# Router logits with the weights as the stationary operand in four column tiles, and the routing steps spread over later stretches

**Trace summary.** One profiled execution on the slowest core, in us unless ns is written; L12 is line 12 of the kernel. 1 busy time (PEld: TensorE's weight loads), 2 busy tenths in 40 slices (PEclk: granted clock), 3 DMA queues, 4 the chain that ended last, 5 costly groups with the idle time before them and its releaser, 6 DMA issues.

```text
span 614.9 us, 10970 instructions
## 1 busy us (share of the span) xinstructions
PE 524.6 (85%) x2868; PEld 311.6 (51%) x2869; DVE 345.0 (56%) x1040; ACT 239.4 (39%) x468; POOL 244.2 (40%) x218
## 2 busy tenths in 40 slices
PE   4746899998798977988689999479999999999990
PEld 3633245544354444433265555157676766767670
DVE  5875556777747757635556663225555555555550
ACT  0256888776647834654324111012222222222220
POOL 5353411120011533442114475605656547564644
PEclk9956999998969967988879999879999999999996
DMA  8903701110011211121054384225656547565634
GB/s 276 354 30 132 212 18 36 45 61 18 17 36 35 88 52 53 60 80 52 19 190 150 105 275 155 91 73 80 116 84 105 99 80 118 86 110 88 103 55 48
DMA packets 41685, 59.75 MB, mean 97 GB/s; under 512 B 6703, under 2 KB 32047, under 8 KB 41168
## 3 DMA queue, kind: packets, MB, share of 16 engines
q0 software_dynamic: 16256, 26.49, 21.2%
q1 hardware_dynamic: 25392, 32.82, 17.9%
HBM read 31.76 MB, written 29.52 MB: 100 GB/s over the span
## 4 chain that ended last, share of the span: by engine, by line
PE 67%; DVE 13%; DMA 7%; issue 5%; ACT 4%; POOL 2%; POOLq 1%; SPq 1%; DVEq 0%; ACTq 0%
PE bankS L955 13%; PE bankS L971 8%; PE bankV L866 7%; PE bankR L741 7%; PE bankS L1006 6%; PE bankQ L741 5%; DMA out<-VR,attn 5%; PE bankV L870 3%; PE bankS L841 2%; PE bankS L853 2%; PE bankR L748 1%; ACT attn L622 1%; PE bankS L1022 1%; PE bankD L944 1%; PE bankQ L962 1%
## 5 line engine op out<-in xcount | busy, mean ns | idle before, releaser
L530 POOL DMA_INDIRECT out<-VR,attn x72 | 111.1, 1544 | 101.2 <-DVE VR L1417 57.0
L955 PE MATMUL bankS<-experts,scores_in 128*128 x288 | 105.0, 498 | 2.1 <-issue 1.1
L473 POOL DMA_INDIRECT sorted_rows<-XR,route x64 | 63.3, 989 | 107.1 <-PE bankD L872 48.6
L622 ACT ACTIVATE attn<-bankS,bias 128x512 f32<-128x512 f32 x128 | 81.1, 680 | 24.3 <-PE bankS L841 24.2
L971 PE MATMUL bankS<-experts,scores_in 96*128 x288 | 74.3, 380 | 0.0
L866 PE MATMUL bankV<-attn,VS 128*32 128x512 f32 x256 | 69.0, 664 | 1.7 <-DVE OTT L1192 1.7
L955 PEld LDWEIGHTS bankS<-experts,scores_in 128*128 128x128 f32 x288 | 52.6, 193 | 34.2 <-issue 9.7
L868 PE MATMUL bankD<-attn,ON 128*32 128x512 f32 x256 | 68.9, 664 | 0.0
L705 ACT ACTIVATE scores_in<-bankS 128x192 f32<-128x192 f32 x72 | 23.8, 330 | 110.8 <-PE bankS L955 110.8
L409 POOL DMA_DIRECT2D x_in<-in_xT x13 | 9.6, 736 | 127.3 <-PE bankQ L741 126.3
L1402 DVE TENSOR_TENSOR scores_in<-scores_in,bankS 128x192 f32<-128x192 f32 x72 | 25.5, 354 | 52.5 <-ACT scores_in L705 52.1
(11 more groups left out here) (252 smaller groups left out, 916.9 us busy)
## 6 DMA issues: line engine op xcount, KB each, us to landing
VS<-sorted_rows SPq DMA_DIRECT2D x72, 130.0 KB, 2.9
x_cols<-X2T SPq DMA_DIRECT2D x16, 256.0 KB, 2.0
scores_in<-x_cols SPq DMA_DIRECT2D x16, 256.0 KB, 2.8
out<-X POOLq DMA_DIRECT2D x8, 512.0 KB, 4.1
x_in<-in_xT POOLq DMA_DIRECT2D x15, 256.0 KB, 3.5
experts<-in_wgu SPq DMA_DIRECT2D x2, 1536.0 KB, 9.1
X<-in_x SPq DMA_DIRECT2D x1, 2048.0 KB, 16.2
experts<-in_wd SPq DMA_DIRECT2D x2, 768.0 KB, 15.9
```

The costliest lines, as they stand in the source:

```text
L473: pool.indirect_dma_start(sorted_rows.rearrange("s p r -> (s p) r"), bass.IndirectOffsetOnAxis(ap=index, axis=0), rows, None, bounds_check ...
L530: pool.indirect_dma_start(out, bass.IndirectOffsetOnAxis(ap=dest[:, i:i + 1], axis=0), y_out[:, i % 4], None, bounds_check=B * N + SPARE - ...
L622: act.activation(Pb[:, u % 2, c, :], bankS[:, c % GH, :], ACT.Exp, bias=bias[:, b, GH * g + c:GH * g + c + 1] if c < GH else biasR[:, b, g ...
L955: last = pe.matmul(gate_bank(k)[:, 0:2 * F], x_col[:, k, c * P:(c + 1) * P], rhs, start=(c == 0), stop=(c == KC - 1))
```

**Old kernel.**

| what | value |
|---|---|
| time, median of 3 | 616.65 us |
| the profiled execution's own time | 616.69 us |
| its span | 614.9 us |
| mean granted clock of TensorE | 0.907 of full |
| busy: TensorE / VectorE / ScalarE / GpSimd | 524.6 / 345.0 / 239.4 / 244.2 us |
| attention, 90 to 320 us: TensorE waiting for VectorE's normalised rows | 27.3 us in 8 waits, the longest 7.3 us, three of 4.1 to 4.4 us |
| granted clock in 130 to 180, 180 to 230, 246 to 298, 298 to 320 us | 0.83, 0.90, 0.84, 0.77 |
| granted clock in 320 to 385 us (shared expert) and TensorE busy | 1.00, 64.7 of 65 us |
| 385 to 404 us | TensorE waits 10.2 us for the first tile of sorted rows |
| 420 to 600 us (routed experts): TensorE busy, clock | 177.9 of 180 us, 1.00 |
| VectorE waiting for the output projection before it adds the residual | 38.3 us in 14 waits |

**Computes.**

```python
x = x + cross_attention(layernorm(x), ctx)        # 16 heads of 16, 154 keys
h = layernorm(x)                                  # 4096 x 256 ("x2")
logits = h @ W_gate_router                        # 4096 x 8
scores = sigmoid(logits)
_, sel = top_k(scores + expert_bias, 2)
w = take(scores, sel); w = w / (w.sum(-1) + 1e-20)
shared = (silu(h @ Wg_s) * (h @ Wu_s)) @ Wd_s
out = shared + for each token: sum over its two experts of w * ffn_expert(h)
x = x + out
```

**Modification.** The router weights are padded from 8 to 32 columns and become the stationary operand; the x2 columns of two pieces (four blocks of 128 tokens) are the moving operand, and the four blocks write the four 32-partition column tiles of one PSUM bank. VectorE copies the bank (128 x 128) once for two pieces. At the end of a part TensorE turns two such copies back to token rows, and ScalarE takes the exponentials from PSUM. The routing of a part begins one pair of units later, and its VectorE steps stand in five places instead of three; the normalisation of the two weights has left `counted` for `weights`. The logits of the last two pieces wait for both pieces, and the routing of the third and the fourth part stands later among the shared expert's quads.

```diff
@@ -110,7 +110,7 @@
         own_sb = sb("own_sb", [P, GH])
         wq_sb = sb("wq_sb", [P, KC, D])
         wp_sb = sb("wp_sb", [P, KC, D])
-        wr_sb = sb("wr_sb", [P, KC, E])
+        wr_sb = sb("wr_sb", [P, KC, 32])
         bp_sb = sb("bp_sb", [P, D])
         gb = sb("gb", [P, 2, HD])
         hmean = sb("hmean", [P, KC, 2, H])
@@ -119,7 +119,7 @@
 
         X1 = sb("X1", [P, TILES, D])
         XR = sb("XR", [P, TILES, ROW])
-        LG = sb("LG", [P, TILES, E])
+        LGT = sb("LGT", [P, PP // 2, P])
         X2T = sb("X2T", [P, 2, TT * D])
         experts = sb("experts", [P, KC * E * 2 * F + FC * E * D])
         attn = sb("attn", [P, 2 * CH * QH + 3 * G * QH // 2])
@@ -646,7 +647,9 @@
             def logit_exps(c):
                 if c >= 1:
                     act.wait_ge(r_tot, c)
-                act.activation(ex, LG[:, PT * c:PT * c + PT, :], ACT.Exp, scale=-1.0).then_inc(r_exp, 1)
+                act.wait_ge(lt_ready, c + 1)
+                rows = (bankR if c < PARTS - 1 else bankD)[:, 0:PT * 32].rearrange("p (t e) -> p t e", e=32)
+                act.activation(ex, rows[:, :, 0:E], ACT.Exp, scale=-1.0).then_inc(r_exp, 1)
 
             for n in range(NB):
                 for g in range(G):
@@ -662,6 +665,9 @@
                         exps(u, (4,))
                         if m >= 0:
                             out_columns(m)
+                        c, step = divmod(m, PP)
+                        if c >= 1 and step == 0:
+                            logit_exps(c - 1)
                         if pc < PIECES:
                             square(pc)
                     else:
@@ -672,10 +678,6 @@
                             high(pc)
                         else:
                             exps(u, (1,))
-                        c, step = divmod(u // 2 - 6, PP)
-                        if c >= 0 and step == 0:
-                            act.wait_ge(o_done, PP * c + PP)
-                            logit_exps(c)
                         exps(u, (2, 3, 4))
                         if pc < PIECES:
                             columns_out(pc)
@@ -723,10 +725,9 @@
                 act.wait_ge(l_xt, k + 1)
                 act.wait_ge(x2t_st[k], 16 * (LATE // 2))
                 act.activation(X2T[:, k, :], late_bank[k], ACT.Copy).then_inc(l_xs, 1)
-            act.wait_ge(o_done, LATE)
-            act.wait_ge(l_done, len(late))
+            shared(1)
             logit_exps(PARTS - 1)
-            for a in range(1, QUADS):
+            for a in range(2, QUADS):
                 shared(a)
             columns(0)
             quads(act, SLOTS, ffn("e", SLOTS))
@@ -877,8 +878,19 @@
                 pe.wait_ge(pv_norm, G * n + G)
                 return times_two(bank, D, lambda t, k: OTT[:, (2 * n + k) % 3, 256 * (m % 2) + t * P:256 * (m % 2) + (t + 1) * P], wp_sb)
 
-            def logits(bank, columns):
-                return times_two(bank, E, lambda t, k: columns[:, (t * KC + k) * P:(t * KC + k + 1) * P], wr_sb)
+            def logits(bank):
+
+                for k in range(KC):
+                    for j in range(2 * TT):
+                        last = pe.matmul(bank[32 * j:32 * j + 32, 0:P], wr_sb[:, k, :], X2T[:, j // TT, ((j % TT) * KC + k) * P:((j % TT) * KC + k + 1) * P],
+                                         start=(k == 0), stop=(k == KC - 1))
+                return last
+
+            def logit_rows(bank):
+
+                for i in range(PP // 2):
+                    last = pe.transpose(bank[:, i * P:(i + 1) * P], LGT[:, i, :], id32[:, :])
+                last.then_inc(lt_ready, 1)
 
             def turned_out(m):
                 pe.wait_ge(x2_ready, m + 1)
@@ -895,10 +907,14 @@
             def routed_out(m):
 
                 pe.wait_ge(x2t_sb, m + 1)
-                c, step = divmod(m - PP - 1, PP)
-                if c >= 0 and step == 0:
-                    counts(c, bankR)
-                logits(bankR, X2T[:, m % 2]).then_inc(lg_ready, 1)
+                c, step = divmod(m, PP)
+                if m % 2 == 1:
+                    logits(bankR).then_inc(lg_ready, 1)
+                elif c >= 1 and step == 0:
+                    pe.wait_ge(o_done, 2 * c)
+                    logit_rows(bankR)
+                elif c >= 1:
+                    counts(c - 1, bankR)
 
             for n in range(NB):
                 for g in range(G):
@@ -918,11 +934,15 @@
                     else:
                         m = 2 * n - 2 + g // 2
                         if m >= 0:
-                            if m >= 1:
-                                pe.wait_ge(o_done, m)
-                            c, step = divmod(u // 2 - 8, PP)
-                            if c >= 0 and step == 0:
-                                pe.wait_ge(r_based, c + 1)
+                            c, step = divmod(m - 1, PP)
+                            if m % 2 == 0:
+                                pe.wait_ge(o_done, m // 2)
+                            else:
+                                pe.wait_ge(x2t_sb, m)
+                                if c >= 1 and step == 0:
+                                    pe.wait_ge(r_exp, c)
+                                if c >= 1 and step == 2:
+                                    pe.wait_ge(r_based, c)
                             out_project(m, bankR).then_inc(y_ready, 1)
                         if pc < PIECES:
                             turned_queries(pc)
@@ -991,7 +1011,6 @@
                 return four
 
             pe.wait_ge(ws_in, 16 * 2)
-            pe.wait_ge(r_based, 3)
 
             def shared_up(a, c):
 
@@ -1034,12 +1053,14 @@
             for k, m in enumerate(late):
                 pe.wait_ge(l_x2, k + 1)
                 turn_two(late_bank[k], XR[:, TT * m:TT * m + TT]).then_inc(l_xt, 1)
-            for k, m in enumerate(late):
-                pe.wait_ge(l_xs, k + 1)
-                logits(late_bank[k], X2T[:, k]).then_inc(l_lg, 1)
+            pe.wait_ge(l_xs, 2)
+            logits(late_bank[0]).then_inc(l_lg, 1)
+            pe.wait_ge(o_done, LATE // 2)
+            counts(2, bankR)
             shared(1)
+            pe.wait_ge(l_done, 1)
+            logit_rows(late_bank[1])
             shared(2)
-            pe.wait_ge(l_done, len(late))
             counts(3, late_bank[0])
             for a in range(3, QUADS):
                 shared(a)
@@ -1214,8 +1235,8 @@
                 last.then_inc(x2_ready, 1)
 
             def out_logits(m):
-                dve.wait_ge(lg_ready, m + 1)
-                dve.tensor_copy(LG[:, TT * m:TT * m + TT, :], bankR[:, 0:TT * E].rearrange("p (t e) -> p t e", e=E)).then_inc(o_done, 1)
+                dve.wait_ge(lg_ready, m // 2 + 1)
+                dve.tensor_copy(LGT[:, (m // 2) % 2, :], bankR[:, 0:P]).then_inc(o_done, 1)
 
             tile_of = lambda a: a.unsqueeze(2).to_broadcast([P, PT, E])
             of_e = lambda a: a.unsqueeze(1).to_broadcast([P, PT, E])
@@ -1229,13 +1250,16 @@
                 link(dve.reciprocal(sc, ex))
                 link(dve.tensor_tensor(sbias, sc, of_e(ebias), ALU.add))
 
-            def chosen(k):
-
-                oh = (oh1, oh2)[k]
+            def best(k):
+
                 link(dve.tensor_reduce(small[:, 1], sbias, AX, ALU.max))
                 link(dve.tensor_tensor(cand, sbias, tile_of(small[:, 1]), ALU.is_equal))
                 link(dve.tensor_tensor(cand, cand, of_e(rev), ALU.mult))
                 link(dve.tensor_reduce(small[:, 2 + k], cand, AX, ALU.max))
+
+            def taken(k):
+
+                oh = (oh1, oh2)[k]
                 link(dve.tensor_tensor(oh, cand, tile_of(small[:, 2 + k]), ALU.is_equal))
                 link(dve.tensor_tensor(cand, oh, sc, ALU.mult))
                 link(dve.tensor_reduce(small[:, 4 + k], cand, AX, ALU.add))
@@ -1253,7 +1277,10 @@
                 if c >= 1:
                     dve.wait_ge(r_sum, c)
                 dve.tensor_copy(total, a_[:, PT - 1, :]).then_inc(r_tot, 1)
-                link(dve.tensor_tensor(slot, a_, oh1, ALU.subtract))
+
+            def weights():
+
+                link(dve.tensor_tensor(slot, cum_b, oh1, ALU.subtract))
                 link(dve.tensor_tensor(slot, slot, oh2, ALU.subtract))
                 link(dve.tensor_tensor(small[:, 6], small[:, 4], small[:, 5], ALU.add))
                 link(dve.tensor_scalar(small[:, 6], small[:, 6], 1e-20, None, ALU.add))
@@ -1291,31 +1318,35 @@
                             norm(u - 2)
                         if pc < PIECES:
                             spreads(pc, 0)
-                        if m >= 0:
+                        if m >= 0 and m % 2 == 1:
                             out_logits(m)
-                        c, step = divmod(u // 2 - 8, PP)
-                        if c >= 0 and step == 0:
+                        c, step = divmod(m - PP, PP)
+                        if c >= 0 and step == 1:
+                            taken(0)
+                            best(1)
```

(35 more changed lines are left out.)

**Forecast.** Through the attention, to about 313 us, TensorE was taken to set the pace, with VectorE close behind. The terms summed as 616.65 - 7 - 6 - 2 + 2 = about 604 us, range 594 to 612 us.

**Effect.** Run time went down by 3.4%.

The changed kernel took 595.71 us (594.1 to 596.34, 4 runs) against 616.88 us for the kernel before in the same measurement: a ratio of 0.9658, interval 0.9635 to 0.968, so 21.2 us faster. The forecast was 604 us.

The account below looks back on a forecast made before the run.

Parts of the forecast that it names:

- The router's work: Router matmuls and loads keep TensorE busy for 20.2 us; with column tiles 6 to 11 us remain, 9 to 14 us go.
- How much of it counts: Of the 9 to 14 us of TensorE work removed, 7 us counted; part would only lengthen waits for VectorE.
- The lumps of VectorE's routing: In the attention, 10 small instructions leave the large lump, about 2.3 us a lump; with the other lumps 6 us gained.
- The clock: Behind the 4.43 us wait, eight projection matmuls took 3.62 us, half speed; shorter stops keep the clock higher: 2 us gained.
- The fourth part's routing: Behind the second shared quad, VectorE holds 28 small instructions before its total; TensorE waits about 2 us, a loss.
- The other side: Shared expert's quads stop repeatedly for delayed routing, the clock falls, costing over 15 us; time ends at 619 us; slower 0.06.

**Why the time fell by more than was forecast.**

The main cause is that TensorE has less to do in the attention and fewer long stops there (six waits over 2 us before, two after), and that its clock holds better. In that stage, which is all of the gain, 12.0 us of router matmuls go, 12.4 us come from unchanged instructions that run at a mean clock of 0.96 instead of 0.87, and 2.5 us are idle time: 26.9 us, of which 6 us are given back elsewhere. With the routing moved alone the kernel took 605.41 us, with the logits in column tiles alone 607.4 us, against 616.75 us before and 595.71 us with both.

- **The router's work.** The forecast was that 9 to 14 us of TensorE work would go, the eight matmuls for a pair of pieces costing 0.5 to 1.2 us. Right: the kernel's router work fell from 20.19 to 7.28 us, and a pair at full clock takes 0.64 us against about 1 us for each single piece before.
- **How much of it counts.** Only 7 us of it were counted, since the rest would lengthen waits for VectorE. That not all of it counts was right: between the kernel with only the routing moved and the one with both changes, router work in the attention fell from 16.85 to 6.26 us, 10.6 us, and idle time rose from 23.5 to 28.8 us, 5.3 us. The waits that grew were others than forecast. Those for VectorE's rows went from 13.5 to 12.5 us, those for ScalarE's exponentials from 4.1 to 6.4 us, and several small ones appeared.
- **The lumps of VectorE's routing.** The second choice, the counts and the weights were one lump of 4.5 us, of which 2.3 us would leave, and all lumps together would give 6 us. Right as a mechanism: the lump became 2.2 us, and one wait of 4.43 us behind it went. With only the routing moved, idle time in the attention fell by 7.7 us. With both changes the waits for VectorE's rows fell by 14.8 us, but idle time in all by only 2.5 us, as other waits came: one of 4.7 us for ScalarE's exponentials. The two terms of 7 and 6 us, 13 us together, stand against 12.0 us of router work and 2.5 us of idle time; that these sums lie so close is partly luck: the waits for rows fell by more than twice the 6 us, and waits that were not forecast took most of it back.
- **The clock: the step that failed, by its size.** Shorter stops were to give back 2 us. Unchanged instructions gave back 12.4 us of busy time in the attention. The forecast priced one place, the projection behind a wait of 4.43 us, which took 3.62 us instead of the 1.89 us of full speed; there the router's matmuls behind it ran at full speed again, in 1.04 us. Behind another wait, of 4.19 us, half speed went on through the router (1.86 us) and the weighted values of the next unit (1.07 us a row instead of 0.62), and other such stretches stand further on. The clock's records hold only full and half speed, so the mean clocks of 0.87 and 0.96 put TensorE at half speed for some 60 of the attention's 230.8 us before and some 16 of its 203.9 us after (an estimate). In the kernel before, with only matmuls of no use put into five waits, the time fell from 616.75 to 606.69 us and the clock in the attention rose from 0.87 to 0.95, with some 17 us of added work (ten repeats of 1.74 us). The Trainium skill, "TensorE: Matmul & The Clock Gate", section "Why this matters for your kernels", warns that idle gaps between bursts of matmuls bring the half rate back. The trace agrees for the wait of 4.19 us: the projection behind it took 3.62 us, and 1.89 us once the wait was filled. Not each half-speed stretch stands behind a long wait, as the last section shows.
- **The fourth part's routing.** TensorE was to lose about 2 us waiting for its total, behind 28 small instructions of VectorE. In the shared expert it lost 2.7 us, but the total itself came in time (the trace has 26 instructions up to it); VectorE's products of the shared expert came late behind the routing and the weights, and TensorE waited 1.65 us in one place. In addition it waited 1.5 us for the x2 columns ahead of the shared expert. Together 4.2 us against the 2 us forecast.
- **The other side.** A stop-and-go shared expert with a falling clock did not occur: that stage's clock was 1.00 in both kernels.

Both halves of the change give clock back: busy time in the attention fell by 9.5 us with the routing alone, where TensorE does the same matmuls, and by 17.9 us with the logits alone, some 6 us more than the router's 12 us. Whether in the second the missing router matmuls themselves or the shorter waits for rows (21.5 instead of 27.3 us) kept the clock was not separated.

**What to carry to other kernels.**

Where TensorE sets the pace and its clock is below full in a stage, price each long stop at the stop plus the half-speed stretch behind it, read to its end from the matmuls' lengths, and do so for every such stop and not for one. Small instructions of another engine that feed it are best split over places where that engine waits anyway. A cheap test of what the clock holds is to fill the stops with matmuls of no use: if the time falls although work was added, the stops cost more than their length.

**What was not expected of the hardware.**

Half speed also began with no long stop just ahead of it. In the kernel after, TensorE waited only 1.23 us (first line), and 1.7 us later its matmuls ran at half speed (second line, 1.07 us a row instead of some 0.6 us); the wait before that one of over 1.1 us lay 15 us back:

```profile
233.62 0.39 PE L904 MATMUL bankR<-route 128*128 128x8 f32 x2 [1.23 <-ACT X2T L645]
...
235.30 1.07 PE L867 MATMUL bankV<-attn,VS 128*32 128x512 f32 x2
```

And where the later routing lets GpSimd issue twelve scatters in a row, from 246.42 to 261.6 us, VectorE stands still for 12.38 us and ScalarE twice for over 5 us, for a cause that the profile names only "remote":

```profile
260.60 0.97 POOL L474 DMA_INDIRECT sorted_rows<-XR,route  x1 [0.30 <-issue]
...
262.10 0.69 DVE L1220 TENSOR_TENSOR X<-X,bankR 128x512 f32<-128x512 f32 x1 [12.38 <-remote]
...
257.81 0.69 ACT L623 ACTIVATE attn<-bankS,biasR 128x512 f32<-128x512 f32 x1 [5.39 <-remote]
...
258.56 0.61 PE L842 MATMUL bankS<-attn,scores_in 32*128 32x512 f16 x8 [4.74 <-ACT attn L623]
```

VectorE goes on 0.5 us after the last of the twelve. What it adds was there before: TensorE's projection ended at 253.8 us, and GpSimd's last addition of the bias at 228.9 us. TensorE loses 4.74 us to ScalarE's stop, followed by a half-speed stretch. With only the routing moved, and with only the logits changed and the routing begun later, VectorE waits 11.9 us in the same place, for the same named cause. The routing of before is not free of it either: with matmuls put into the waits, VectorE waits 6.7 us in that way during eight scatters in a row. Whether the scatters hold the engines, or something else at that time does, was not tried.
